# The routing arithmetic of a four-layer conditional network cut into portions between the tiles of its first layer

**Profiler page.** One profiled execution on the slowest core, in us unless ns is written; L12 is line 12 of the kernel. 1 busy time (PEld: TensorE's weight loads), 2 busy tenths in 40 slices (PEclk: granted clock), 3 DMA queues, 4 the chain that ended last, 5 costly groups with the idle time before them and its releaser, 6 DMA issues. The chain is left out here.

```text
span 1274.2 us, 27922 instructions
## 1 busy us (share of the span) xinstructions
PE 1203.7 (94%) x8180; PEld 1059.9 (83%) x8180; DVE 887.2 (70%) x1352; ACT 709.7 (56%) x1185; POOL 479.0 (38%) x780
## 2 busy tenths in 40 slices
PE   6969999999999999999999999678998999999898
PEld 5958888888888888888888888578998999999787
DVE  6746677767766677677667767346876898888575
ACT  2435555555555555555555555235665877777353
POOL 5532333334323432343234312221322567667222
PEclk8989999999999999999999999898999999999999
DMA  5122444444444444444444444295554355543122
GB/s 152 54 99 77 161 162 154 156 162 163 154 156 163 163 154 156 163 163 154 156 163 163 153 157 166 70 219 180 191 179 146 125 178 193 172 173 124 26 49 68
DMA packets 57122, 185.29 MB, mean 145 GB/s; under 512 B 6368, under 2 KB 29152, under 8 KB 57056
## 3 DMA queue, kind: packets, MB, share of 16 engines
q1 hardware_dynamic: 57056, 184.45, 43.4%
HBM read 177.09 MB, written 7.34 MB: 145 GB/s over the span
## 5 line engine op out<-in xcount | busy, mean ns | idle before, releaser
L663 PE MATMUL bank<-xg,whl 128*128 128x256 f32 (+1 forms) x896 | 288.6, 322 | 22.1 <-POOL xg L1352 10.5
L665 PE MATMUL bank<-xg,whl 128*128 128x256 f32 (+1 forms) x896 | 286.8, 320 | 0.0
L664 PE MATMUL bank<-xg,whl 128*128 128x256 f32 (+1 forms) x896 | 286.7, 320 | 0.0
L663 PE MATMUL bank<-ahl,whl 128*128 128x256 f32 (+1 forms) x608 | 208.8, 343 | 24.1 <-DVE ahl L1603 18.4
L665 PE MATMUL bank<-ahl,whl 128*128 128x256 f32 (+1 forms) x608 | 202.8, 334 | 0.0
L663 PEld LDWEIGHTS bank<-xg,whl 128*128 128x128 f32 x896 | 170.9, 191 | 38.0 <-POOL xg L1352 10.7
L664 PE MATMUL bank<-ahl,whl 128*128 128x256 f32 (+1 forms) x608 | 202.5, 333 | 0.0
L664 PEld LDWEIGHTS bank<-xg,whl 128*128 128x128 f32 x896 | 171.2, 191 | 13.3
L665 PEld LDWEIGHTS bank<-xg,whl 128*128 128x128 f32 x896 | 171.0, 191 | 13.2
L1045 ACT ACTIVATE ahl<-bank 128x512 fp32r<-128x512 f32 x136 | 81.7, 601 | 157.1 <-DVE bank L1127 157.1
L882 POOL TENSOR_TENSOR acc<-acc,y 128x128 f32 x168 | 104.5, 622 | 152.9 <-DVE y L1174 56.7
(11 more groups left out here) (191 smaller groups left out, 2664.1 us busy)
## 6 DMA issues: line engine op xcount, KB each, us to landing
raw<-in_w SPq DMA_DIRECT2D x208, 768.0 KB, 4.4
acc<-in_x SPq DMA_DIRECT2D x8, 512.0 KB, 3.6
parts<-w_parts SPq DMA_DIRECT2D x16, 256.0 KB, 5.8
out<-gel SPq DMA_DIRECT2D x24, 128.0 KB, 2.4
stage<-in_weight SPq DMA_DIRECT2D x16, 128.0 KB, 3.9
stage<-in_mask SPq DMA_DIRECT2D x16, 128.0 KB, 4.0
w_parts<-stage SPq DMA_DIRECT2D x32, 64.0 KB, 3.6
w_parts<-last SPq DMA_DIRECT2D x16, 64.0 KB, 3.7
```

The lines of the kernel that those rows point to most:

```text
L663: mm(out, w_lo, x_hi, start=start, stop=False, **kw)
L664: mm(out, w_hi, x_lo, start=False, stop=False, **kw)
L665: return mm(out, w_hi, x_hi, start=False, stop=stop, **kw)
```

**Timings so far.**

| what | before |
|---|---|
| median of 3 runs | 1275.96 us |
| the profiled execution: its own time | 1275.96 us |
| the profiled execution: its span | 1274.2 us |
| mean granted TensorE clock | 0.979 of full speed |
| PE busy | 1203.7 us (94%) |
| DVE busy | 887.2 us (70%) |
| ACT busy | 709.7 us (56%) |
| POOL busy | 479.0 us (38%) |
| first LoRA matmul starts | 7.64 us |
| last LoRA matmul starts | 71.88 us |
| first matmul of the next layer starts | 80.83 us |

**Computes.**

```python
x = x + L0(x, cond_8)   # LoRA: x W_base^T + b, plus 2 * sum_e cond[b,e] * (x A_e^T) B_e^T, 8 experts of rank 16
x = x + L1(x, cond_8)   # top-2 of 8 gated MLPs (256 -> 1024 -> 256), softmax weights, plus a shared MLP
x = x + L2(x, cond_8)   # one of 8 gated MLPs, chosen by argmax of cond_8
x = x + L3(x, cond_8)   # per batch a mixed matrix: sum_g cond[b,g] * weight[g] * mask, plus bias
```

**Patch.** VectorE's routing steps are put into functions that are called between the pairs of tiles: `counts` after pair 0, `sizes` after pair 1, nothing after pair 2, `places` after pair 3, `experts` after pair 4, `slots` after pair 5. The softmax steps go ahead of the first split of weights and of the first `tile_in`. TensorE's products with the one-hot rows go from after pair 0 to after pair 4. GpSimd makes `ysel` before it waits for `ROUTED`, so before the tables. No step is added or taken away.

```diff
         @block.gpsimd
+            pool.wait_ge(s_small, mark["small"])
+            ystep(pool.memset(ysel[:, :, :, :, :], 0.0))
...
+            ystep(pool.memset(ysel[0:ROWP, 1, :, :, :], 0.0))
             pool.wait_ge(s_route, ROUTED)
...
-            pool.wait_ge(s_small, mark["small"])
-            ystep(pool.memset(ysel[:, :, :, :, :], 0.0))
...
-            ystep(pool.memset(ysel[0:ROWP, 1, :, :, :], 0.0))
         @block.vector
-            for b in (1, 0):
-                dve.wait_ge(s_w0hi, 2 - b)
...
-                tile_in(1 - b)
             dve.wait_ge(s_exp, 1)
             step(nc.vector.reduce_sum(prob[:, 0:1], ex, AX_X))
...
+            for b in (1, 0):
+                dve.wait_ge(s_w0hi, 2 - b)
...
+                tile_in(1 - b)
             dve.wait_ge(s_small, mark["small"])
             step(nc.vector.tensor_scalar(wexp, wexp, SCALING, None, ALU.mult))
-            for k in range(2):
-                step(nc.vector.tensor_scalar(wb[:, k, :], ones, prob[:, 10 + k:11 + k], None, ALU.mult))
-            dve.wait_ge(s_sel, 1)
...
-            pair(0, False)
-            dve.wait_ge(s_table, N_TABLE)
...
-            pair(1, False)
-            dve.wait_ge(s_sel, 2)
...
-            with dve.Fori(2, N_TILE0 // 2 - 1) as i:
+            def counts():
+                # wb, the counts by expert, rounded to the block sizes
+            def sizes():
+                # fcnt, run, rank, late: up to ROUTED
+            def places():
+                dve.wait_ge(s_table, N_TABLE)
+                # onehot
+            def experts():
+                # eblk1, eblk2: the expert of each block
+            def slots():
+                dve.wait_ge(s_sel, 2)
+                # wslot1, bslot1, wtok, wslot2, bslot2
+            between = (counts, sizes, None, places, experts, slots)
+            for i, routing in enumerate(between):
+                pair(i, False)
+                if routing is not None:
+                    routing()
+            with dve.Fori(len(between), N_TILE0 // 2 - 1) as i:
                 pair(i, False)
         @block.tensor
             pair(0, False)
+            with pe.Fori(1, 5) as i:
+                pair(i, False)
             pe.wait_ge(s_route, mark["onehot"])
...
-            with pe.Fori(1, N_TILE0 // 2 - 1) as i:
+            with pe.Fori(5, N_TILE0 // 2 - 1) as i:
                 pair(i, False)
```

More of the change, by code:

```diff
@@ L323, in _, with ystep @@
             steps = [0]
+            def ystep(ins):
+                steps[0] += 1
+                ins.then_inc(s_ysel, 1)
+                pool.wait_ge(s_ysel, steps[0])
+            pool.wait_ge(s_small, mark["small"])
+            ystep(pool.memset(ysel[:, :, :, :, :], 0.0))
+            ystep(pool.tensor_copy(mem["band"][:, :], band32))
+            for part, v, first_row, last_row in ((0, 0, 0, 3), (1, 0, 3, 4), (1, 1, 0, 2), (2, 1, 2, 3)):
+                if (part, v) in ((1, 0), (2, 1)):
+                    ystep(pool.tensor_copy(ypart, yrep))
+                    ystep(pool.tensor_tensor(yrep, yrep, ypart, ALU.subtract))
+                rows = slice(first_row * ROWP, last_row * ROWP)
+                n = rows.stop - rows.start
+                for s in range(SL):
+                    ystep(pool.tensor_tensor(
+                        ysel[rows, v, :, s, :], yrep[rows].rearrange("p (g b) -> p g b", g=NG),
+                        delta[rows, s:s + 1].unsqueeze(2).broadcast_to([n, NG, GB]), ALU.mult))
+            ystep(pool.memset(ysel[0:ROWP, 1, :, :, :], 0.0))
+            steps[0] = 0
             def step(ins):
@@ L412, in _ @@
             mark["hot"] = steps[0]
+            dve.wait_ge(s_exp, 1)
+            step(nc.vector.reduce_sum(prob[:, 0:1], ex, AX_X))
+            step(nc.vector.reciprocal(prob[:, 1:2], prob[:, 0:1]))
+            step(nc.vector.tensor_scalar(prob[:, 2:4], ex[:, 0:2], prob[:, 1:2], None, ALU.mult))
+            step(nc.vector.tensor_tensor(prob[:, 4:5], prob[:, 2:3], prob[:, 3:4], ALU.add))
+            step(nc.vector.reciprocal(prob[:, 5:6], prob[:, 4:5]))
+            step(nc.vector.tensor_scalar(prob[:, 6:8], prob[:, 2:4], prob[:, 5:6], None, ALU.mult))
+            step(nc.vector.tensor_scalar(prob[:, 8:10], prob[:, 6:8], 1.0 - 1.0 / 12, None, ALU.mult))
+            step(nc.vector.scalar_tensor_tensor(prob[:, 10:12], prob[:, 6:8], 1.0 / 12, prob[:, 8:10],
+                                                ALU.mult, ALU.add))
             def tile_in(t):
@@ L426, in _ @@
                 tile_in(1 - b)
[L428 to L434, removed]
@@ L435, in _ @@
-            step(nc.vector.tensor_scalar(prob[:, 8:10], prob[:, 6:8], 1.0 - 1.0 / 12, None, ALU.mult))
-            step(nc.vector.scalar_tensor_tensor(prob[:, 10:12], prob[:, 6:8], 1.0 / 12, prob[:, 8:10],
-                                                ALU.mult, ALU.add))
             dve.wait_ge(s_small, mark["small"])
             step(nc.vector.tensor_scalar(wexp, wexp, SCALING, None, ALU.mult))
-            for k in range(2):
-                step(nc.vector.tensor_scalar(wb[:, k, :], ones, prob[:, 10 + k:11 + k], None, ALU.mult))
@@ L458, in _ @@
-            assert steps[0] == ROUTED
             def sum_out(t, u):
@@ L517, in _ @@
-            step(nc.vector.tensor_copy(mem["wslot2"][:, :], b7[:, 320:320 + SLOTS2]))
-            step(nc.vector.tensor_copy(mem["bslot2"][:, :], b7[0:1, 416:416 + SLOTS2]))
-            assert steps[0] == N_ROUTE
-            with dve.Fori(2, N_TILE0 // 2 - 1) as i:
+            def counts():
+                for k in range(2):
+                    step(nc.vector.tensor_scalar(wb[:, k, :], ones, prob[:, 10 + k:11 + k], None, ALU.mult))
+                dve.wait_ge(s_sel, 1)
+                for row, n, over in ((0, 16, 0), (1, 16, 0), (2, 16, PAIR - 1), (3, 24, BLK - 1)):
+                    step(nc.vector.tensor_scalar(icnt[:, row, :], b7[:, n:n + NE], float(over), None, ALU.add))
+                for row, size in ((0, EIGHT), (1, BLK), (2, PAIR), (3, BLK)):
+                    step(nc.vector.tensor_scalar(icnt[:, row, :], icnt[:, row, :], size.bit_length() - 1,
+                                                 size.bit_length() - 1,
+                                                 ALU.logical_shift_right, ALU.logical_shift_left))
@@ new lines, in sizes @@
+            def sizes():
+                step(nc.vector.tensor_copy(fcnt, icnt))
+                step(nc.vector.tensor_copy(run[:, 0, 0, 0:NE], fcnt[:, 0, :]))
+                step(nc.vector.tensor_tensor(run[:, 0, 0, NE:].rearrange("p (a e) -> p a e", a=2),
+                                             fcnt[:, 1:3, :], fcnt[:, 0:2, :], ALU.subtract))
+                step(nc.vector.tensor_copy(run[:, 0, 1, 0:NE], fcnt[:, 3, :]))
+                step(nc.vector.tensor_copy(rank, b7[:NB, 0:16].rearrange("p (a e) -> p a e", a=2)))
+                step(nc.vector.tensor_tensor(late, rank[:, 0, :].unsqueeze(1).broadcast_to([NB, 2, NE]),
+                                             fcnt[:NB, 0:2, :], ALU.is_ge))
+                assert steps[0] == ROUTED
@@ new lines, in places @@
+            def places():
+                dve.wait_ge(s_table, N_TABLE)
+                for k in range(3):
+                    width = ROUTED1 if k < 2 else SLOTS2
+                    step(nc.vector.tensor_scalar(onehot[:, k * ROUTED1:k * ROUTED1 + width], iota_s[:, :width],
+                                                 hpos[:, k, 0:1], None, ALU.is_equal))
+                mark["onehot"] = steps[0]
+            def experts():
+                for a, n, n_e, starts in ((0, n_routed, LEVELS * NE, starts1), (1, N_TOP1, NE, starts2)):
+                    over = ended[:, 0:n * n_e].rearrange("p (n e) -> p n e", e=n_e)
+                    step(nc.vector.tensor_tensor(over, starts.unsqueeze(2).broadcast_to([1, n, n_e]),
+                                                 run[0:1, 1, a, 0:n_e].unsqueeze(1).broadcast_to([1, n, n_e]),
+                                                 ALU.is_ge))
+                    if a == 0:
+                        step(nc.vector.tensor_tensor(over, over, level_of.unsqueeze(1).broadcast_to([1, n, n_e]),
+                                                     ALU.mult))
+                    step(nc.vector.reduce_sum(n_ended[:, :n], over, AX_X))
+                    dst = mem["eblk1"][:, N_SHARED:] if a == 0 else mem["eblk2"][:, :]
+                    step(nc.vector.tensor_scalar(dst, n_ended[:, :n], float(NE - 1), None, ALU.min))
@@ new lines, in slots @@
+            def slots():
+                dve.wait_ge(s_sel, 2)
+                step(nc.vector.tensor_copy(mem["wslot1"][:, NB:], b7[:, 0:ROUTED1]))
+                step(nc.vector.tensor_copy(mem["bslot1"][:, NB:], b7[0:1, 160:160 + ROUTED1]))
+                for j in range(PAIR):
+                    rows = slice(j * TOK, (j + 1) * TOK)
+                    pairs = b7[rows, SLOT2 - NB:ROUTED1].rearrange("p (n j) -> p n j", j=PAIR)
```

(4 more changed lines are left out.)

**After the run.** New time over old: 0.9978, so close to no change.

The changed kernel takes 1271.34 us (median of 20 runs, 1268.45 to 1272.91) where the kernel before takes 1274.5 us (20 runs beside it, 1270.63 to 1276.07): a ratio of 0.9978 with a 95% interval of 0.997 to 0.9986, so about 3 us faster. The profiled execution took 1270.66 us, with a span of 1268.9 us.

The account below looks back on a forecast made before the run. TensorE should be the limit in the LoRA layer but at times waits for VectorE's routing steps; 6.9 + 2.5 - 4 = 5.4 us, with about 1 us more 6.5 us, gives 1269.5 us, range 1265 to 1273.5.

Parts of the forecast that it names:

- 7.9 us of idle going: LoRA layer: TensorE's idle stretches of 2.99, 2.79 and 1.12 us go, 6.9 us together, plus about 1 us from a smaller wait.
- 4 us coming back: Routing steps still run on VectorE in the LoRA layer: 3 us of TensorE idle from the expert portion, about 1 us from smaller ones.
- clock term: LoRA layer: part of the half clock that followed TensorE's idle goes too, a gain put at 2.5 us over the layer.
- Three idle stretches of TensorE go, with the half clock behind them.: Before the first B matmuls 2.99 us, before the one-hot products 2.79, later 1.12; 6.9 us together, plus 2.5 us from the clock.
- The low parts of the output pile up until about 31 us and are cleared long before the layer ends.: GpSimd's table ends late enough that output low parts pile up until about 31 us; cleared long before the LoRA layer ends.
- the way to the other side: Portions each stall TensorE with half clock, GpSimd's longer burst slows VectorE: 6.5 us and 1 more return, 1277 us; slower 0.04.
- The expert portion gives 3 us back, the smaller ones about 1 us.: VectorE's expert portion, about 4.3 us in one piece, exceeds its slack: 3 us of TensorE idle; smaller portions about 1 us.
- The selectors fill time in which GpSimd was idle.: Making the selectors before the tables uses idle time of GpSimd, but the table then ends later; no separate size given.

**Why the prediction was right in direction and too large.**

The forecast was 1269.5 us, 6.5 us faster, within 1265 to 1273.5; the kernel came to 1271.34 us, inside the range, and 3.2 us faster than the kernel before in the same series. About half of the forecast gain came, and the probability of 0.75 stood on a gain of over 0.3%, where 0.22% was measured.

The main cause of the small gain is a clash between GpSimd and VectorE. The change lets GpSimd make eight of its subtractions back to back beside VectorE's one-hot rows and tiles, and seven VectorE instructions took 7.1 us longer in them. With those eight subtractions left out, and nothing else changed, the kernel took 1263.7 us, ratio 0.9908, and the next layer began 6.6 us earlier than in the changed kernel.

From the first LoRA matmul to the end of the last one, with the same 396 matmuls in each trace:

| kernel | length | TensorE busy | TensorE idle |
|---|---|---|---|
| before | 64.52 us | 55.24 us | 9.28 us |
| changed | 60.79 us | 52.77 us | 8.02 us |
| changed, eight low parts left out | 54.33 us | 50.39 us | 3.94 us |
| VectorE's portions, GpSimd's selectors not moved (two traces) | 59.17, 58.66 us | 53.47, 53.21 us | 5.70, 5.45 us |

The forecast had 7.9 us of idle going, 4 us coming back and 2.5 us from the clock. Without the eight low parts idle fell by 5.3 us, and TensorE's busy time for the same matmuls, which take longer at the half clock, by 4.9 us: 10.2 us where the sum had 6.4. The eight low parts then cost 6.5 us of the layer, 4.1 us as idle and 2.4 us as busy time, and for them the sum had nothing. That the time lies inside the range is luck: a clock term at about half its size and a clash at nothing worked against each other.

- *Three idle stretches of TensorE go, with the half clock behind them.* Two went. The waits of 2.99 us before the first B matmuls and 2.79 us before the one-hot products are gone; from 20 to 33 us TensorE is busy for 13.00 of 13.00 us. The third, of 1.12 us, the prediction put down to routing steps too. In the kernel before it stood behind VectorE's subtractions beside a row of four GpSimd subtractions, as the timelines of GpSimd and VectorE before show:

```profile
33.74 5.65 POOL L385 TENSOR_TENSOR xhl<-acc,xhl  x4 [0.49 <-POOL ysel L380]
```

```profile
35.35 1.20 DVE L481 TENSOR_TENSOR ahl<-y,ahl 128x256 fp32r<-128x256 f32 x1
```

With the selectors moved alone, which leaves the routing steps where they were and takes this row away, the wait was 0.36 us. The whole change made the row eight long, and TensorE's wait beside it became 3.81 us. The clock moved with the idle stretches. In the windows of the kernel before (stretch; length, then busy us of TensorE, its weight loads, VectorE, ScalarE and GpSimd; granted clock; DMA), three stretches were granted the half level (1.2 GHz) or nearly so, each behind idle of TensorE:

```profile
15.60:18.60 3.00, 3.00 (x14) 3.00 (x15) 2.28 (x6) 1.35 (x3) 2.37 (x8) 0.50 0.38 139
25.00:28.60 3.60, 3.60 (x19) 3.51 (x18) 3.40 (x9) 0.19 (x1) 2.99 (x8) 0.56 0.53 146
39.00:42.50 3.50, 3.50 (x20) 3.50 (x19) 1.71 (x4) 2.12 (x5) 1.67 (x2) 0.51 0.00 0
```

After the change there is one, behind its new wait:

```profile
38.00:42.00 4.00, 0.39 (x3) 0.39 (x4) 3.96 (x6) 1.52 (x3) 4.00 (x4) 0.99 0.00 0
42.00:45.30 3.30, 2.91 (x14) 2.62 (x14) 3.30 (x7) 1.57 (x3) 0.69 (x1) 0.50 0.00 0
```

- *The low parts of the output pile up until about 31 us and are cleared long before the layer ends.* This is the step that failed. The table did end there and the pile was cleared by 42.69 us, but clearing it wasn't free, and the sum had no term for it. Eight GpSimd subtractions back to back held up seven VectorE instructions by 7.1 us: 1.01, 1.08, 2.85, 1.10 and 1.08 us over their lengths without the burst, the 2.85 us for three one-hot rows together. TensorE idled for 5.2 us between 33 and 45 us because of it (0.21, 0.83, 3.81 and 0.39 us). The prediction did name the slow `tile_in` of 1.76 us, but only as the way to the other side, together with a stall from each portion.

- *The expert portion gives 3 us back, the smaller ones about 1 us.* The first was mis-sized, the second came about as said. In the changed kernel the expert portion is behind a wait of 0.68 us; that VectorE had caught up while TensorE ran at the half clock and through the one-hot products is likely, but no run shows it. Without the burst the expert portion costs 1.78 us. Cutting it into two halves with the burst in place gave nothing (ratio 0.9972, next layer 0.2 us later). Behind two of the smaller portions TensorE idled for 0.97 and 0.20 us in the changed kernel.

- *The selectors fill time in which GpSimd was idle.* True of GpSimd, and still no gain. The selectors moved alone left the time where it was (ratio 1.0009, 0.9999 to 1.0019). The portions without the selectors moved took 1268.51 and 1268.64 us in two series (ratios 0.9954 and 0.9951), less than both parts together with 0.9978. Moving the selectors forward brought the burst forward by 12 us, from 44.26 to 31.95 us, onto the one-hot rows. With the selectors behind the tables the burst was longer, fourteen low parts in 21.27 us. It met tiles, one split of weights and the slot copies, which read PSUM, and TensorE idled less (table above). Holding the burst back to just behind the one-hot rows didn't help: it then fell on the expert portion, which grew from 5.1 to 7.7 us, and TensorE waited 5.29 us in one piece.

The pattern of who is held up is that of the Trainium skill, SBUF — State Buffer, section Who interferes with whom: GpSimd has the same port pair as VectorE's second one, as an exclusive lock; an instruction of VectorE with two SBUF inputs, beside one of GpSimd that reads SBUF, or a `tensor_scalar` in a two-port mode, can block there, and one with at most one SBUF input outside those modes can't. This case agrees: subtractions of two SBUF operands went from 0.42 to 1.43 us beside GpSimd subtractions that read SBUF, while instructions with a PSUM operand kept 0.42 and 0.87 us. The one-hot `tensor_scalar` rows went from 0.89 to 3.74 us; in which mode they ran, no run shows.

What stays open: how much of the 2.7 us between the changed kernel and the one with the portions but without the selectors moved is the place of the burst. The next layer begins only 1.4 and 2.0 us earlier in the two traces of the latter; the rest lies in stretches where the programs are the same. The changed kernel without the burst and with the experts halved was not tried.

**What to carry to other kernels.**

When work is moved off a critical path on one engine, look at what the engine beside it will run at the new time: here most of the arithmetic fitted into VectorE's slack, and a backlog on GpSimd, released all at once by a late table, took the slack away. Subtractions of two SBUF operands and `tensor_scalar` steps from SBUF to SBUF should be kept clear of back-to-back GpSimd work, while those that read one operand from PSUM lost nothing in it. In a trace such a clash shows as the same line with two lengths (0.42 and 1.43 us), not as idle time of VectorE, so compare minimum and maximum of a line before trusting its mean.

**What the runs showed of the hardware that was not expected.**

Three one-hot rows beside the burst took 3.74 us, 1.25 us each, about the length of one GpSimd subtraction (1.28 to 1.30 us alone); without the burst all three took 0.89 us. So each of these short instructions lost about 0.95 us, nearly a whole instruction of the other engine. Not each subtraction of two SBUF operands loses as much: with the portions but without the selectors moved, three of them took 0.41 us inside the burst, at 48.54, 57.31 and 62.70 us. A reduction over one SBUF operand took 0.97 us inside the burst and 0.96 us without it, so not every VectorE instruction that reads SBUF alone is held up. And in the kernel with the low parts left out an idle stretch of 1.78 us left the granted clock at 1.00 from 45 to 57 us, where that of 3.81 us in the changed kernel was followed by 3.3 us at 0.50. The length of a wait alone doesn't tell: in the two traces of the kernel with the portions but without the selectors moved, the same two waits (1.43 and 0.81 us, 1.42 and 0.81 us) were followed by 0.56 from 48.5 to 51 us in one, and in the other by 1.00 until 56 us, with 0.56 from 56 to 59 us behind two later waits (1.39 and 0.82 us).
